# Routed expert tiles in pairs, with the inner rows split 128 and 48

**Profile.** The page is one execution under the profiler, slowest core; times in us unless marked ns, Lnnn a source line. Parts: engine busy times, 40 slices in busy tenths (PEclk is TensorE's granted clock), DMA queues, the critical chain, the costliest instruction groups (busy, mean ns, idle before and its releaser), DMA issues.

```text
span 764.5 us, 15811 instructions
## 1 busy us (share of the span) xinstructions
PE 619.0 (81%) x4135; PEld 469.8 (61%) x4135; DVE 471.2 (62%) x1416; ACT 197.6 (26%) x417; POOL 350.7 (46%) x381
## 2 busy tenths in 40 slices
PE   2999988987976541099999999999999989988881
PEld 2455655654654330087788888788888878855541
DVE  2349488668466662079965666556666656626886
ACT  2246755653553220021111111111111111110000
POOL 0024223668688877334444444444454444422333
PEclk9999999999876765589999999999999999999996
DMA  8006920121222226868889889999999988743652
GB/s 292 0 1 175 286 78 26 46 92 51 78 92 100 78 100 206 257 194 255 248 251 283 259 273 280 273 271 288 279 284 276 268 228 218 197 163 123 213 196 75
DMA packets 94180, 140.47 MB, mean 184 GB/s; under 512 B 14656, under 2 KB 69677, under 8 KB 94144
## 3 DMA queue, kind: packets, MB, share of 16 engines
q1 hardware_dynamic: 56512, 90.83, 39.5%
q10 hardware_dynamic: 25344, 23.65, 10.9%
q0 software_dynamic: 12288, 25.56, 9.7%
HBM read 103.70 MB, written 44.65 MB: 194 GB/s over the span
## 4 chain that ended last, share of the span: by engine, by line
PE 45%; DVE 19%; DMA 14%; issue 9%; POOL 5%; ACTq 4%; ACT 3%; POOLq 0%; SPq 0%; DVEq 0%
DMA xg<-expert_inputs 12%; PE PS L786 10%; PE PS L797 7%; DVE acc L1509 4%; POOL expert_inputs L1559 4%; ACTq L1044 4%; PE PS L500 3%; PE PS L775 3%; PE PS L839 3%; PE PS L847 2%; PE PS L634 2%; PE PS L657 2%; PE PS L521 2%; PE PS L512 2%; PE PS L522 1%
## 5 line engine op out<-in xcount | busy, mean ns | idle before, releaser
L1583 POOL DMA_INDIRECT choice_rows<-yb,dest x160 | 160.5, 1003 | 202.9 <-DVE yb L1435 187.3
L786 PE MATMUL PS<-xgT,w1b 128*88 128x128 f32 x1280 | 169.5, 276 | 4.9 <-DVE xgT L1416 4.8
L797 PE MATMUL PS<-w2b,hx 88*128 88x256 f32 x640 | 164.3, 379 | 0.0
L786 PEld LDWEIGHTS PS<-xgT,w1b 128*88 128x88 f32 x1280 | 148.2, 158 | 10.4 <-DVE xgT L1416 8.2
L1040 ACT ACTIVATE hx<-PS 88x256 f32<-88x256 f32 x160 | 60.8, 380 | 285.7 <-PE PS L786 219.3
L1559 POOL DMA_INDIRECT expert_inputs<-h,slot_i x96 | 105.7, 1101 | 26.6 <-issue 25.2
L797 PEld LDWEIGHTS PS<-w2b,hx 88*128 88x128 f32 x640 | 108.7, 190 | 8.8
L1435 DVE COPY yb<-PS 128x256 f32<-128x256 f32 x160 | 67.8, 424 | 74.3 <-PE PS L797 69.3
L775 PE MATMUL PS<-cs,xg 128*128 128x128 f32 x320 | 63.7, 281 | 51.3 <-DMA xg<-expert_inputs 51.1
L1416 DVE COPY xgT<-PS 128x256 f32<-128x256 f32 x160 | 66.8, 417 | 54.5 <-PE PS L775 51.3
L775 PEld LDWEIGHTS PS<-cs,xg 128*128 128x128 f32 x320 | 43.4, 143 | 75.0 <-issue 31.8
(11 more groups left out here) (162 smaller groups left out, 750.7 us busy)
## 6 DMA issues: line engine op xcount, KB each, us to landing
w1b<-w_t SPq DMA_DIRECT2D x160, 176.0 KB, 4.3
w2b<-w_t SPq DMA_DIRECT2D x160, 176.0 KB
xg<-expert_inputs ACTq DMA_DIRECT2D x160, 131.5 KB, 5.2
yg<-choice_rows SPq DMA_DIRECT2D x16, 768.0 KB, 4.4
expert_inputs<-zero_rows SPq DMA_DIRECT2D x8, 1052.0 KB, 15.2
mod_row<-modulation_rows SPq DMA_DIRECT2D x8, 512.0 KB, 4.2
choice_rows<-yb,dest POOLq DMA_INDIRECT x160
out<-acc ACTq DMA_DIRECT2D x16, 128.0 KB, 2.8
```

The lines of the kernel that those rows point to most:

```text
L786: last = mm(PS[0:IP, 4 + b, i * P:(i + 1) * P], w1b[:, slot, c, i * IP:(i + 1) * IP], xgT[:, b, c, :], start=(c == 0), stop=(c == EC - 1))
L797: last = mm(PS[:, 6 + b, 0:E], hx[:, slot % PARTS, i, :], w2b[:, slot, i, :], start=(i == 0), stop=(i == IC - 1))
L1583: g.indirect_dma_start(out=y_dram, out_offset=bass.IndirectOffsetOnAxis(ap=dest[:, tile % RING:tile % RING + 1], axis=0), in_=yb[:, tile % ...
```

**Timings so far.**

| what | value |
|---|---|
| time, median of 3 runs (lowest to highest) | 763.82 us (760.92 to 764.04) |
| the profiled execution: time, span of the core | 766.26 us, 764.5 us |
| TensorE matmul (PE) busy | 619.0 us, 81% of the span |
| TensorE weight load (PEld) busy | 469.8 us, 61% |
| VectorE (DVE) busy | 471.2 us, 62% |
| ScalarE (ACT) busy | 197.6 us, 26% |
| GpSimd (POOL) busy | 350.7 us, 46% |
| moved by DMA | 140.47 MB, mean 184 GB/s |
| share of 16 DMA engines: weights queue, rows queue, scatters | 39.5%, 10.9%, 9.7% |

**Reference program.**

```python
probs = softmax(x @ gate_w.T)                       # x: (2048, 256), gate_w: (64, 256)
topk_w, topk_idx = top_k(probs, 6)
topk_w = topk_w / sum(topk_w)
h = silu(einsum('th,eih->tei', x, experts_w1))      # experts_w1: (64, 176, 256)
y = einsum('tei,ehi->teh', h, experts_w2)           # experts_w2: (64, 256, 176)
routed_out = einsum('teh,te->th', y, combine)       # combine holds topk_w at the six experts of a token
shared_out = (silu(g) * u) @ shared_down.T          # g, u = split(x @ shared_gate_up.T), 352 each
```

**Change tried.** Tiles are worked in pairs. The 176 inner rows of a tile are split into 128 and 48; the 48 of the pair's first tile go to partitions 0 to 47 and those of its second to 64 to 111, in the inner product's output, in the silu and in the outer product's operands. The inner products of a pair share one PSUM bank, and one silu, one copy of the turned rows, one copy of the outer product and one set of destination operations serve both tiles. Each tile's weights come as one run of 608 columns on 128 partitions (the whole first matrix and 128 rows of the second) and one of 256 columns on 48 partitions; a slot's runs are both issued when the outer product four pairs before is done. The loops of TensorE, ScalarE and VectorE over the tiles are written out; SyncE keeps its loop. One step of the choice shares goes with each pair.

```diff
@@ -51,14 +51,17 @@
-IC = 2
-IP = INNER // IC
+REST = INNER - P
+PAIR = 2
+WCOLS = EC * INNER + E
...
-PARTS = 4
+YPAIRS = 3
...
+PAIRS = SLOT_TILES // PAIR
+RPAIRS = RING // PAIR
@@ -202,14 +205,13 @@
-        hit = late("hit", [P, RING, TOPK])
...
-        dest = late("dest", [P, RING], U32)
-        xgT = late("xgT", [P, 2, EC, P])
-        w1b = late("w1b", [P, RING, EC, INNER])
-        w2b = late("w2b", [IP, RING, IC, E])
-        hx = late("hx", [IP, PARTS, IC, P])
-        yb = late("yb", [P, PARTS, E])
+        dest = late("dest", [P, 2 * RING], U32)
+        xgT = late("xgT", [P, 2, PAIR, EC, P])
+        wb = late("wb", [P, RING, WCOLS])
+        wr = late("wr", [P, RPAIRS, E])
+        hx = late("hx", [P, 2, 3 * P])
+        yb = late("yb", [P, YPAIRS, PAIR, E])
@@ -412,9 +413,10 @@
-                sp.dma_start(w1b[:, slot, :, :].rearrange("p c i -> p (c i)"), w1_t[bass.ds(e, 1)].rearrange("a p n -> p (a n)"))\
-                    .then_inc(s_w1[slot], 16)
-                return w2b[:, slot, :, :].rearrange("p c h -> p (c h)"), w2_t[bass.ds(e, 1)].rearrange("a p n -> p (a n)")
+                half = 64 * (slot % PAIR)
+                sp.dma_start(wb[:, slot, :], w_t[bass.ds(e, 1)].rearrange("a p n -> p (a n)")).then_inc(s_we[slot], 16)
+                sp.dma_start(wr[half:half + REST, slot // PAIR, :], w_rest[bass.ds(e, 1)].rearrange("a p n -> p (a n)"))\
+                    .then_inc(s_we[slot], 16)
@@ -436,14 +438,12 @@
-                    tile = RING * r + slot
-                    then(sp, s_m1, tile - RING + 1)
-                    later = weights(expert[slot], slot)
-                    then(sp, s_m2, tile - RING + 1)
-                    sp.dma_start(*later).then_inc(s_w2[slot], 16)
-
-            for part in range(PARTS):
-                sp.wait_ge(s_yd[part], 16 * (SLOT_TILES // PARTS))
+                    if slot % PAIR == 0:
+                        then(sp, s_m2, RPAIRS * r + slot // PAIR - RPAIRS + 1)
+                    weights(expert[slot], slot)
+
+            for part in range(YPAIRS):
+                sp.wait_ge(s_yd[part], 16 * PAIR * len(range(part, PAIRS, YPAIRS)))
@@ -768,65 +768,60 @@
             mm(PS[:, 0, 0:SLOT_TILES], C("ones", NEXP), e_over[:, :], start=True, stop=True).then_inc(s_e, 1)
...
+            def turn(p):
+                for t in range(PAIR):
+                    pe.wait_ge(s_xg[(PAIR * p + t) % RING], 16 * (p // RPAIRS + 1))
+                for t in range(PAIR):
+                    for c in range(EC):
+                        last = nc.tensor.transpose(PS[:, p % 2, (EC * t + c) * P:(EC * t + c + 1) * P],
+                                                   xg[:, (PAIR * p + t) % RING, c * P:(c + 1) * P], ident)
+                last.then_inc(s_xt, 1)
+
+            def inner(p):
+                bank = PS[:, 2 + p % 2, :]
+                pe.wait_ge(s_xT, p + 1)
+                if p >= 2:
+                    pe.wait_ge(s_hx, p - 1)
+                for t in range(PAIR):
+                    slot = (PAIR * p + t) % RING
+                    pe.wait_ge(s_we[slot], 16 * 2 * (p // RPAIRS + 1))
+                    for c in range(EC):
+                        mm(bank[:, t * P:(t + 1) * P], wb[:, slot, c * INNER:c * INNER + P], xgT[:, p % 2, t, c, :],
+                           start=(c == 0), stop=(c == EC - 1))
                 for c in range(EC):
...
+                    for t in range(PAIR):
+                        slot = (PAIR * p + t) % RING
+                        last = mm(bank[64 * t:64 * t + REST, PAIR * P:3 * P], wb[:, slot, c * INNER + P:(c + 1) * INNER],
+                                  xgT[:, p % 2, t, c, :], start=(c == 0), stop=(c == EC - 1))
                 last.then_inc(s_m1, 1)
...
+            def outer(p):
+                pe.wait_ge(s_hx, p + 1)
+                if p >= 2:
+                    pe.wait_ge(s_yb, p - 1)
+                at = 4 + 2 * (p % 2)
+                for t in range(PAIR):
+                    mm(PS[:, at + t, 0:E], hx[:, p % 2, t * P:(t + 1) * P],
+                       wb[:, (PAIR * p + t) % RING, EC * INNER:WCOLS], start=True, stop=False)
+                for t in range(PAIR):
+                    rows_ = slice(64 * t, 64 * t + REST)
+                    last = mm(PS[:, at + t, 0:E], hx[rows_, p % 2, PAIR * P:3 * P], wr[rows_, p % RPAIRS, :],
+                              start=False, stop=True)
                 last.then_inc(s_m2, 1)
...
             pe.wait_ge(s_eo, 2)
...
+            turn(0)
+            for p in range(PAIRS + 1):
+                if p + 1 < PAIRS:
+                    turn(p + 1)
+                if p < PAIRS:
+                    inner(p)
+                if p >= 1:
+                    outer(p - 1)
             pe.wait_ge(s_ws, 16 * 4)
             pe.wait_ge(s_h2k, B)
...
+            pe.wait_ge(s_yb, PAIRS)
             def shared(j, first=False):
                 for i, (c0, cn_) in enumerate(SH_CHUNKS):
@@ -1032,13 +1027,11 @@
             a(lg[:, :], lg[:, :], ACT.Exp).then_inc(s_ex, 1)
-            def inner_silu(tile, slot, first=False):
-                b = slot % 2
-                act.wait_ge(s_m1, tile + 1)
-                if not first:
-                    act.wait_ge(s_m2, tile - PARTS + 1)
-                a(hx[:, slot % PARTS, :, :].rearrange("p i n -> p (i n)"), PS[0:IP, 4 + b, 0:IC * P], ACT.Silu)\
-                    .then_inc(s_hx, 1)
+            def inner_silu(p):
+                act.wait_ge(s_m1, p + 1)
+                if p >= 2:
+                    act.wait_ge(s_m2, p - 1)
+                a(hx[:, p % 2, :], PS[:, 2 + p % 2, 0:3 * P], ACT.Silu).then_inc(s_hx, 1)
             def starts(part):
                 _, values_ = nc.values_load_multi_w_load_instructions(
@@ -1057,21 +1050,18 @@
...
+            HALF_RING = RING // 2
+            for p in range(RPAIRS, PAIRS):
+                if p % 2 == 0:
+                    first = 2 * RING * (p // RPAIRS) + RING + PAIR * (p % RPAIRS)
+                    start = starts(flat[:, first:first + HALF_RING])
+                act.wait_ge(s_xt, p - RPAIRS + 1)
+                act.wait_ge(s_dest, p - RPAIRS + 1)
+                for t in range(PAIR):
+                    rows_of(start[PAIR * (p % 2) + t], (PAIR * p + t) % RING)
+                inner_silu(p - RPAIRS)
+            for p in range(PAIRS - RPAIRS, PAIRS):
+                inner_silu(p)
@@ -1408,33 +1398,33 @@
             dve.sem_inc(s_eo, 1)
...
+            def copy_x(p):
+                dve.wait_ge(s_xt, p + 1)
+                if p >= 2:
+                    dve.wait_ge(s_m1, p - 1)
+                v.tensor_copy(xgT[:, p % 2, :, :, :].rearrange("p t c n -> p (t c n)"), PS[:, p % 2, :]).then_inc(s_xT, 1)
+
+            def destination(p):
+                tiles_ = slice(PAIR * p, PAIR * (p + 1))
+                slots_ = slice(PAIR * (p % RPAIRS), PAIR * (p % RPAIRS + 1))
+                for t in range(PAIR):
+                    dve.wait_ge(s_xg[(PAIR * p + t) % RING], 16 * (p // RPAIRS + 1))
+                ids = xg[:, slots_, E:E + TOPK]
+                v.tensor_tensor(ids, ids, row_all[:, tiles_].unsqueeze(2).broadcast_to([P, PAIR, TOPK]), ALU.is_gt)\
                     .then_inc(s_hit, 1)
...
+                dve.wait_ge(s_hit, p + 1)
+                v.tensor_reduce(rank[:, slots_], xg[:, slots_, E:W], AX_X, ALU.add).then_inc(s_rank, 1)
+                dve.wait_ge(s_rank, p + 1)
+                to = slice(PAIR * (p % (2 * RPAIRS)), PAIR * (p % (2 * RPAIRS) + 1))
+                v.tensor_tensor(dest[:, to], rank[:, slots_], row_base[:, tiles_], ALU.add).then_inc(s_dest, 1)
+
+            def copy_y(p):
+                part, before = p % YPAIRS, p // YPAIRS
+                at = 4 + 2 * (p % 2)
+                dve.wait_ge(s_m2, p + 1)
+                if before:
+                    dve.wait_ge(s_yd[part], 16 * PAIR * before)
+                v.tensor_copy(yb[:, part, :, :], PS[:, at:at + 2, 0:E]).then_inc(s_yb, 1)
             def share(step):
                 if step == 1:
@@ -1460,35 +1450,20 @@
...
+            copy_x(0)
+            for p in range(PAIRS + 1):
+                if p + 1 < PAIRS:
+                    copy_x(p + 1)
+                if p < PAIRS:
+                    destination(p)
+                if p >= 1:
+                    copy_y(p - 1)
+                if 2 <= p < 2 + SHARES:
+                    if p > 2:
+                        dve.wait_ge(s_share, p - 2)
+                    share(p - 1)
@@ -1578,11 +1553,12 @@
-                pool.wait_ge(s_yb, tile + 1)
-                pool.wait_ge(s_dest, tile + 1)
-                g.indirect_dma_start(out=y_dram, out_offset=bass.IndirectOffsetOnAxis(ap=dest[:, tile % RING:tile % RING + 1], axis=0),
-                                     in_=yb[:, tile % PARTS, :], in_offset=None, bounds_check=TOK * TOPK - 1,
-                                     oob_is_err=False).then_inc(s_yd[tile % PARTS], 16)
+                p, at = tile // PAIR, tile % (2 * RING)
```

(52 more changed lines are left out.)

**Forecast.** The prediction took DMA time, near 1.9 us per tile and 1.98 with gaps, as the bound: early tiles save 10 us, others 13, fill and drain give back 1 or 2, making 742 us, range 722 to 766.

**After the run.** The edit saved 5.0% of the run time.

The changed kernel took 724.17 us (four runs, 722.7 to 724.4) against 762.93 us for the kernel before in the same runs: a ratio of 0.950, with an interval of 0.946 to 0.954. The profiled execution has a span of 722.3 us against 764.5 us. Times are medians of all runs of a kernel, ratios leave out its slow runs (over 1.5% above its fastest), and the two kernels whose 88-row weight run is padded to 96 rows were profiled in such a run, so their profiles are not read.

What follows compares the result with a forecast made beforehand.

Steps and rivals of the forecast that it cites:

- The 48-row products share the array: Expert stage, TensorE: the two 48-row remainders of a pair run side by side, 0.44 us each, twice that if not.
- A pair needs 3.06 us: Expert stage, TensorE: 0.44 us turning, 0.87 inner, 0.87 outer, two remainders of 0.44; 3.06 us per pair against 3.92.
- TensorE then no longer sets the pace: Expert stage: at 1.53 us per tile TensorE falls below the DMA engines' about 1.92 us per tile.
- The bytes stay at 1.92 us of DMA time per tile: Expert stage, DMA: 92% of 2.09 us per tile, less a few hundredths; floor near 1.9 us, 1.98 with gaps.
- The other tiles: Expert stage after the early tiles: 124 tiles save 0.1 us each, 13 us.
- Early tiles are held by VectorE and will reach 2.0: Early expert tiles, VectorE 95% busy with share operations: from 2.3 to 2.0 us; about 36 save 0.27 each, 10 us.
- Slower if the weights come late: Expert stage: TensorE waits for weights in each pair; at 2.25 us per tile about 780 us; slower by over 0.5%: chance 0.14.
- Fill and drain give back 1 or 2 us: Ends of the expert stage: the longer fill and drain of a pair costs 1 or 2 us of the saving.

**Why the direction was right and the gain too small.**

The changed kernel takes 724.2 us, 39 us less; 742 was forecast, with 722 as the lower bound. The main cause is that idle gaps of TensorE in the expert stage were closed: the stage went from 352.3 to 306.4 us in the profiled executions. TensorE's own work there is 160 x 1.96 = 313.6 us before and 80 x 3.75 = 300.0 after, so 13.6 us come from shorter products and the other 32.3 from what lies beyond them (38.7 before, 6.4 after): waits, and in both kernels a start at a granted clock of 0.50 until about 329 us. Gaps can be closed without the change: with only the gather requests of the kernel before sent about three tiles earlier (and ScalarE's loop written out for it) it took 748.0 us, and the stage lost 23.4 us in its fastest execution; with the share steps thinned as well, 741.2 us and 28.0. In the changed kernel a pair's rows are asked for just before the silu of four pairs earlier, so eight tiles ahead in place of four.

- **The 48-row products share the array: right.** They take 0.57 and 0.63 us per pair. On the full array they would need about 0.87 each, as eight products of 128 columns or four of 256 did in the kernel before.
- **A pair needs 3.06 us: wrong, it takes 3.75.** The step left out what lies between products of different array shape. A pair changes shape four times and is 0.69 us longer than its streams, 0.17 per change if all of it lies there; with the products reordered for one change less a pair took 3.55 us. The Trainium skill, page TensorEngine Tiling (Array Packing), section Tiling Modes, states that a change of mode drains the engine. The trace agrees: the weight load of the 48-wide inner products starts only with these products (both at 505.05 us), whereas that of the 128-wide ones, which keep the shape of the turning before them, starts 0.1 us ahead (503.96 and 504.06 us).
- **TensorE then no longer sets the pace: wrong.** It does, mostly gap-free at 3.75 us per pair. With only half of the long weight run loaded, 152 KB less per tile, the DMA share fell to 0.78, and the pair stayed at 3.75 us (721.1 us).
- **The bytes stay at 1.92 us of DMA time per tile, a few hundredths less with 176 weight rows in place of 216, so the floor is near 1.9, and 1.98 with gaps: wrong in its sizes, and this is where the gain was missed.** The 1.92 was read rightly (92% of a 2.09 us period) and holds as long as the weight runs stay as they were: between 500 and 550 us it was 1.94 us per tile with the gather requests earlier, 1.91 with the share steps thinned too, and 2.01 in pairs with 88-row runs. With the new runs of 128 and 48 rows the same bytes took 1.78 us (95% of 1.87), so they took off 0.14 us and not a few hundredths. The gaps were mis-sized too. The other tiles were to save 0.1 us each; between 500 and 600 us they saved 0.22. Before, 19.7 us of the stage, 0.12 per tile, were waits for gathered rows, and late requests caused them: with requests earlier the waits were gone, while the DMA share rose to 0.97. That the period of 1.87 us came out near the forecast floor is luck, as it is TensorE's 3.75 us per pair and not the DMA time.
- **Early tiles are held by VectorE and will reach 2.0: right, but too careful.** Between 345 and 360 us they went from 2.39 to 1.84 us, 0.55 saved where 0.27 was put. The sum counted 36 such tiles; the kernel has 22 share steps, one to a tile. Thinning the share steps alone, on top of earlier rows, took 4.6 us off the stage.
- **Slower if the weights come late: a real risk that the change as a whole keeps away.** The pairs with 88-row products and 88-row runs took 756.1 us with 12.1 us of waits for weights at 22 places, a stage of 338.3 us in place of 306.4; 13.6 of these 31.9 us are the shorter products. For the other 18.3 the numbers speak for the new runs: with 88-row runs a tile takes 2.01 us of DMA time and 1.96 of TensorE's, with the new ones 1.78 and 1.87, so weights that are asked for late still land in time; no run puts the old runs alone into the changed kernel, so this is not shown. Padding the 88-row run to 96 rows brought about 1% (ratio 0.979 after 0.989) and about 1% in the kernel before too; halving the 608-column rows in the changed kernel took the DMA time to 1.85 us and cost some 4 us, with intervals that overlap. The Trainium skill, page DMA: Bandwidth & Descriptors, section on why a DMA increments its semaphore by 16 and not by 1, says that a copy goes to the largest number of engines up to 16 that divides the size of its slowest dimension, which makes 11 for 88 rows and 16 for 128, 96 or 48. Both gains of about 1% agree in direction, and no row here shows single engines. Which property of the new runs does most stays open.
- **Fill and drain give back 1 or 2 us: not seen by itself.** All that the stage holds beyond its 80 pairs is 6.4 us, with 1.6 us of waits and the slow start in it. What is given back lies after the stage: from the first product of the shared expert to the end it takes 92.4 us against 89.1. Of the four down projections there two ran at a lower clock and took 7.1 us, not 5.46; before it was only the last one.

**What to carry to other kernels.**

A busy share of 92% on a resource does not say that it is the limit; look which wait recurs, and when the late thing was asked for. Here asking for gathered rows about three tiles earlier, some 6 us, was worth 16 us by the medians (763.9 to 748.0), with the DMA engines busier than before. Share times period, the busy time per tile, is the better figure for a floor, but it belongs to the transfers as they are cut: 1.91 to 2.01 us in four kernels with the old weight runs, 1.78 us for the same bytes in the new ones. Packing small products side by side gave 14 us, since changes of array shape took back 0.69 of the 0.86 us per pair that the packing freed. A coarser grain that gives one transfer more lead takes it from another: pairs helped the gathered rows and hurt the weights (756.1 us with the old products and runs), and only together with the split and its new runs did they bring the full gain.

**What the runs showed of the hardware.**

TensorE's clock fell twice in the shared expert after short idle times. Windows of the changed kernel (stretch in us, its length; PE, PEld, DVE, ACT, POOL busy with instructions; granted clock, DMA share, GB/s):

```profile
655.00:660.00 5.00, 2.81 (x8) 0.90 (x7) 4.82 (x10) 0.59 (x1) 2.25 (x4) 0.99 0.54 184
660.00:662.00 2.00, 2.00 (x6) 1.56 (x6) 1.87 (x4) 0.00 (x0) 0.65 (x1) 0.50 0.97 301
...
664.00:666.00 2.00, 2.00 (x11) 1.76 (x10) 1.89 (x4) 0.00 (x0) 0.69 (x1) 1.00 0.90 307
```

After 2.19 us without work, which ended at 659.78 us, TensorE ran at half clock (1.2 GHz) from 660 to past 662 us and then at full speed (2.4 GHz) again. An idle time of the same 2.19 us was not followed by a fall everywhere: in the kernel before, after the one that ended at 723.24 us, the clock was 1.00 from 725 to 740 us, and after the one that ended at 741.19 us it was 0.50 between 743 and 745.
